# Row maxima seven steps ahead of the scores instead of eight, with a projection and the turn of the maxima exchanged

**Profile.** The page is one execution under the profiler, slowest core; times in us unless marked ns, Lnnn a source line. Parts: engine busy times, 40 slices in busy tenths (PEclk is TensorE's granted clock), DMA queues, the critical chain, the costliest instruction groups (busy, mean ns, idle before and its releaser), DMA issues.

```text
span 1184.4 us, 23528 instructions
## 1 busy us (share of the span) xinstructions
PE 1124.7 (95%) x7257; PEld 574.8 (49%) x7261; DVE 912.3 (77%) x1322; ACT 828.7 (70%) x1689; POOL 663.2 (56%) x1003
## 2 busy tenths in 40 slices
PE   9899999999999999999999999899999999999986
PEld 6322232222222222222222222289999999999952
DVE  6788999999999999999999999854545544343335
ACT  2488888889889889888888888854444344345627
POOL 4423547676676676676676654666545433433336
PEclk9999999999999999999999999999999999999999
DMA  4443334334344343443443345353434333321147
GB/s 148 138 145 110 121 115 128 123 115 139 124 125 132 121 131 116 131 131 109 137 127 122 119 147 154 98 113 88 90 76 104 83 80 75 78 64 40 43 144 290
DMA packets 162955, 138.42 MB, mean 117 GB/s; under 512 B 77443, under 2 KB 139527, under 8 KB 162832
## 3 DMA queue, kind: packets, MB, share of 16 engines
q1 hardware_dynamic: 153576, 118.57, 35.1%
q0 software_dynamic: 8688, 18.14, 4.5%
q10 hardware_dynamic: 568, 0.20, 0.1%
HBM read 94.59 MB, written 42.19 MB: 115 GB/s over the span
## 4 chain that ended last, share of the span: by engine, by line
PE 48%; DVE 39%; issue 9%; DMA 2%; SPq 1%; ACT 0%; POOL 0%; ACTq 0%; DVEq 0%; POOLq 0%
DVE rowmax_sb L1029 31%; PE ring_ps L786 11%; PE mx_ps L767 10%; PE mx_ps L757 10%; PE ring_ps L638 5%; PE acc_ps L650 5%; DVE TN_sb L1038 3%; PE mx_ps L627 3%; PE mx_ps L819 1%; PE ring_ps L685 1%; DVE stats_sb L1061 1%; PE ring_ps L819 1%; DVE meanvar_sb L1068 1%; DMA xT_sb<-xT 1%; PE ring_ps L693 1%
## 5 line engine op out<-in xcount | busy, mean ns | idle before, releaser
L842 ACT ACTIVATE probs_sb<-ring_ps 128x512 f32<-128x512 f32 x1024 | 558.4, 598 | 96.7 <-PE ring_ps L638 81.4
L1029 DVE TENSOR_REDUCE rowmax_sb<-mx_ps 128x4 f32<-128x2048 f32 x256 | 586.0, 2289 | 29.9 <-PE mx_ps L627 24.3
L638 PE MATMUL ring_ps<-region_sb 74*128 74x512 bf16 x1024 | 311.4, 384 | 2.1 <-ACT probs_sb L842 2.0
L650 PE MATMUL acc_ps<-probs_sb,values_sb 128*32 128x512 f32 x2048 | 272.3, 604 | 0.0
L1701 POOL DMA_INDIRECT y_d<-probs_sb,values_sb x135 | 133.0, 985 | 194.6 <-DVE probs_sb L1342 170.4
L638 PEld LDWEIGHTS ring_ps<-region_sb 74*128 74x128 bf16 x1024 | 79.2, 97 | 312.7 <-ACT probs_sb L842 272.4
L917 ACT ACTIVATE xT_sb<-region_sb 128x512 f32 x78 | 49.2, 630 | 185.7 <-PE mx_ps L767 184.3
L1557 POOL DMA_INDIRECT rows_d<-sent_sb,pos_sb x128 | 130.1, 1017 | 41.1 <-issue 19.2
L1350 DVE TENSOR_TENSOR probs_sb<-mx_ps,probs_sb 128x1024 f32<-128x1024 f32 (+1 forms) x78 | 84.4, 1082 | 78.1 <-PE mx_ps L767 78.1
L627 PE MATMUL mx_ps<-k_maxima_sb,q_maxima_sb 32*128 32x512 bf16 x1024 | 101.2, 385 | 40.0 <-DVE rowmax_sb L1029 39.8
L786 PE MATMUL ring_ps<-region_sb,probs_sb 128*128 x1080 | 135.7, 277 | 1.4 <-DVE probs_sb L1350 1.4
(11 more groups left out here) (196 smaller groups left out, 1152.2 us busy)
## 6 DMA issues: line engine op xcount, KB each, us to landing
region_sb<-q_parts_d SPq DMA_DIRECT2D x64, 288.0 KB
region_sb<-k_parts_d SPq DMA_DIRECT2D x64, 288.0 KB
k_parts_d<-k_parts_sb SPq DMA_DIRECT2D x46, 256.0 KB, 2.5
k_maxima_sb<-k_parts_d SPq DMA_DIRECT2D x128, 64.0 KB
probs_sb<-y_d SPq DMA_DIRECT2D x32, 256.0 KB, 6.5
q_maxima_sb<-q_parts_d SPq DMA_DIRECT2D x126, 64.0 KB
values_sb<-rows_d SPq DMA_DIRECT2D x57, 132.0 KB, 2.2
q_parts_d<-q_parts_sb SPq DMA_DIRECT2D x15, 384.0 KB
```

Source lines behind the costliest of these rows:

```text
L638: nc.tensor.matmul(bank, KS[b % 2][0:KR + MR, h, P * c:P * (c + 1)], QS[b % 2][0:KR + MR, h, :], start=True, stop=True).then_inc(s_ring_re ...
L650: last = nc.tensor.matmul(acc_ps[VW * j:VW * (j + 1), 0, :], VE[b % 2][:, c, HG * g + j, :], PT[u % 2][:, j, c, :], start=(c == 0), stop=( ...
L842: nc.scalar.activation(PT[u % 2][:, i // QC, i % QC, :], ring_bank("st", u, i), ACT.Exp, scale=SCALE).then_inc(s_ring_done, 1)
L1029: V.tensor_reduce(rowmax[u % 2][:, :].rearrange("p (j c) -> p j c", c=QC)[:, :, c], mx_ps[:, :, :], axis=AXX, op=ALU.max, negate=True).the ...
```

**Timings so far.**

| | before |
|---|---|
| median of 3 runs | 1188.76 us |
| the profiled execution's own time | 1186.6 us |
| its span | 1184.4 us |
| TensorE matmul busy | 1124.7 us (95%) |
| VectorE busy | 912.3 us (77%) |
| ScalarE busy | 828.7 us (70%) |
| GpSimd busy | 663.2 us (56%) |
| row-max reductions (L1029) | 256, 2.289 us each |
| mean granted TensorE clock | 0.997 |

**Task.**

```python
def _L0_attn_ref(x, Wq, bq, Wk, bk, Wv, bv, Wo, bo):      # x: 16 x 512 x 128, H = 16, dk = 8
    Q = heads(x @ Wq.T + bq)
    K = heads(x @ Wk.T + bk)
    V = heads(x @ Wv.T + bv)
    scores = jnp.einsum('bhqd,bhkd->bhqk', Q, K) / jnp.sqrt(jnp.float32(dk))
    probs = jax.nn.softmax(scores, axis=-1)
    intervened = probs.at[:, :, :, 0].set(0.0)
    denom = jnp.clip(intervened.sum(axis=-1, keepdims=True), 1e-09, None)
    intervened = intervened / denom
    combined = probs + LAMBDA * (intervened - probs)
    attn_out = jnp.einsum('bhqk,bhkd->bhqd', combined, V)
...
x = _layernorm(x + _L0_attn_ref(x, ...), axis=-1)
x = _layernorm(x + _L0_ffn_ref(x, ...), axis=-1)
```

**Change tried.** The maxima run seven even steps ahead of the scores in place of eight: at period p and pair c (steps 2c and 2c+1) the part 4p + c + 7 of all maxima is computed, counted four to a unit. The turn of the maxima of unit p+1 goes from step 1 to step 3 on TensorE and ScalarE, and the projections that stood at step 3 (k1, v0, q0) go to step 1. On GpSimd the split of the turned maxima stands one reduction later, also in the lead-in. The hunks on VectorE and ScalarE do the same as those on TensorE; the same move of the split stands in all four branches on GpSimd.

```diff
@@ in the schedule
+        LEAD = 2 * QC - 1
...
+        def maxima_at(p, c):
+
+            n = QC * p + c + LEAD
+            return divmod(n, QC) if 0 <= n < QC * UNITS else (None, None)
...
-        BEHIND = {(0, 3): ("k1", 2), (1, 3): ("v0", 1), (1, 5): ("v1", 1), (1, 7): ("px", -2),
-                  (2, 5): ("wo0", -1), (2, 7): ("wo1", -1), (3, 3): ("q0", 3), (3, 5): ("q1", 3), (3, 7): ("k0", 3)}
+        BEHIND = {(0, 1): ("k1", 2), (1, 1): ("v0", 1), (1, 5): ("v1", 1), (1, 7): ("px", -2),
+                  (2, 5): ("wo0", -1), (2, 7): ("wo1", -1), (3, 1): ("q0", 3), (3, 5): ("q1", 3), (3, 7): ("k0", 3)}
...
-                if k == 1 and is_unit(p + 1):
+                if k == 3 and is_unit(p + 1):
                     ring_at["mT", p + 1] = ring_count
@@ TensorE
-                    if k % 2 == 0 and is_unit(p + 2):
-                        maxima(p + 2, c)
-                        if p + 2 in (0, 1):
+                    u, part = maxima_at(p, c)
+                    if k % 2 == 0 and u is not None:
+                        maxima(u, part)
+                        if p < 0:
 
                             for n in range(8):
-                                nc.tensor.matmul(acc_ps[:, 0, :], QM[p + 2][:, 0:P], KM[p + 2][:, :], start=True, stop=True)
+                                nc.tensor.matmul(acc_ps[:, 0, :], QM[u][:, 0:P], KM[u][:, :], start=True, stop=True)
...
-                    if k == 1 and is_unit(p + 1):
+                    if k == 3 and is_unit(p + 1):
                         negmax_to_rows(p + 1)
@@ GpSimd
             def beside_reduction(p, w):
 
-                if is_unit(p + 2):
-                    pool.wait_ge(s_mx_ready, QC * (p + 2) + w + 1)
+                u, part = maxima_at(p, w)
+                if u is not None:
+                    pool.wait_ge(s_mx_ready, QC * u + part + 1)
...
             split_rest(1, 0)
-            beside_reduction(-1, 1)
+            beside_reduction(-1, 2)
             split_negmax(0)
             split_lead(1, 1)
...
                     beside_reduction(p, 1)
-                    if is_unit(p + 1):
-                        split_negmax(p + 1)
                     if is_seq(b + 1):
                         values_with_bias(b + 1)
                     beside_reduction(p, 2)
+                    if is_unit(p + 1):
+                        split_negmax(p + 1)
```

More of the change, by code:

```diff
@@ L1240, in _ @@
                         sums_by_query(p - 2)
-                    if k % 2 == 0 and is_unit(p + 2):
-                        maxima(p + 2, k // 2)
+                    u, part = maxima_at(p, k // 2)
+                    if k % 2 == 0 and u is not None:
+                        maxima(u, part)
                     if is_seq(b - 1):
@@ L1604, in _ @@
                     beside_reduction(p, 1)
+                    scatter_chunk(b - 3, 0)
+                    beside_reduction(p, 2)
                     if is_unit(p + 1):
                         split_negmax(p + 1)
-                    scatter_chunk(b - 3, 0)
-                    beside_reduction(p, 2)
                     if is_seq(b + 2):
```

**Estimate beforehand.** The prediction took one loop of maxima matmuls and VectorE's reduction, about 2.8 us per pair, as the bound. Lead-in +2.8, steady state -1.6, end +0.3 and idle 0.4 us gave +1.9 us, 1190.6 us, range 1188.0 to 1193.2.

**Outcome.** Change in run time: +0.53%.

The changed kernel takes 1193.03 us, the median of 9 runs (1190.61 to 1194.22), against 1187.42 us for the kernel before in the 9 runs beside it (1184.51 to 1189.72). The ratio is 1.0053, with a 95% interval of 1.0042 to 1.0064: it is slower by half a per cent. The time still lies inside the range of 1188.0 to 1193.2 us, at its edge, but the change of 5.6 us between the medians is three times the 1.9 us of the forecast. The profiled execution took 1193.88 us at a span of 1191.6 us, 7.28 us over the profiled one of before; both lie about 0.8 us off their medians, in opposite directions.

The account below looks back on a forecast made before the run.

Parts of the forecast that it names:

- The lead-in: Before the first scores: the wait for xT now has one more loop turn behind it, so they come later, +2.8 us.
- the 0.4 us for a longer idle before the cold start: Lead-in: 0.4 us added for TensorE's longer idle before the cold start and for ScalarE's fuller first step.
- All of it passed on, since the loop then runs without a break: After the first scores: the whole 2.8 us delay reaches the kernel's time, as the loop then runs unbroken.
- The steady state: Projection shares the slow pair with VectorE's transpose; the next pair falls to 2.80 us, 45 times 0.035 us: -1.6 us.
- The end: At the end one pair more carries maxima matmuls of 0.40 us, costing 0 to 0.4 us: +0.3 us.
- within 0.2%: Whole kernel: time within 0.2% of the kernel before, chance 0.55, against faster 0.08 and slower 0.37.

**Why the prediction was wrong.**

The main cause of the half per cent was foreseen and came out larger: in the lead-in TensorE waits for xT, the transposed input of sequence 2, at the first projection that reads it. The change puts this projection one pair earlier, so that one more turn of maxima and reduction (2.80 us) stands between the wait and the first scores. With only this projection put back at its old step in the lead-in, the kernel fell from 1193.03 to 1189.04 us, half of the loss in ratio. With the wait taken away in both kernels (xT loaded first) the changed one was the faster, 1184.78 against 1186.83 us, and its first scores came 2.77 us earlier instead of 4.28 us later.

Point by point:

- **The lead-in: "the first scores come one turn later, not earlier: +2.8 us".** The turn is right: putting the projection back moved the first scores by 2.94 us. But they came 4.28 us later. The term that was mis-sized is the 0.4 us for a longer idle before the cold start (and a fuller first step of ScalarE): it was 1.01 us, as the stretch from the projection to the first scores grew from 7.74 to 11.55 us with a turn of 2.80 us in it. TensorE stood for 7.50 us in place of 2.43 us, and its granted clock was 0.73 from 37.3 to 49.0 us, a mix of its levels of 1.2 and 2.4 GHz; eight filling matmuls behind the wait took 3.59 us, where they take 1.90 us at full clock. With matmuls filled into the wait the stretch from projection to first scores fell from 11.55 to 9.32 us. The remaining 0.47 us is that xT itself came later. That this is owed to the change is not shown: the wait ended at 37.37 us in the changed kernel, but at 35.85 us in one that differs from it only by a VectorE wait behind the lead-in, and at 36.90 and 37.31 us in two with the old lead-in. The Trainium skill (TensorE: Matmul & The Clock Gate, section "What's actually happening") has the clock at just these two levels; the two durations of the same eight matmuls agree, 3.59 us being close to twice 1.90 us.
- **"All of it passed on, since the loop then runs without a break".** The step missed a second wait. The turned maxima of unit 1 land late: TensorE waits for them until 60.95 us, and the pair takes 3.69 us in place of 2.80. The change turns them one pair later with respect to the scores, and behind the wait for xT the stores of sequence 1 and the loads ahead of their DMA in SyncE's queue are late as well; which of the two it takes was not separated. This wait also swallowed the 1.5 us that the filled matmuls had won at the first scores; the time stayed at 1193.71 us. The wait vanished where the projection was put back.
- **The steady state, forecast to give back 1.6 us because the projection hides beside the transpose.** This is the step that failed outright. A sequence went from 45.49 to 45.53 us; with three single late pairs of 0.3 to 0.5 us (two new, one gone) the measured loss between periods 4 and 60 was 1.10 us, so the term was off by 2.7 us. The intended part did work: the pair that lost its projection fell from 2.83 to 2.80 us and from 2.86 to 2.80 us. In a sequence this gave 0.08 us, where about 0.1 us was forecast. Two things took it back. First, the forecast left out that a semaphore wait of VectorE moves with the maxima. It stands ahead of the reduction of a unit's first part, which the lead of seven moves out of the pair with the transpose into the next one. The pairs that end with the transpose fell by 0.20 us in a sequence, and those behind them rose by 0.28 us, from 2.80 to 2.90 us in three of four. Without this wait the idle time before the reduction fell from 0.58 to 0.51 us and the pair from 2.90 to 2.83 us. So the slow pair moved, and the pair that was to take in the projection for nothing became the slow one. Of the 0.28 us, 0.24 us go with the wait; the other 0.04 us stay open. Second, the moved split shifts GpSimd's work onto VectorE's small routing operations. In the changed kernel one of them takes 0.42 us in place of 0.18 us in every sequence and its pair rises by 0.04 us. With only the turn, the projection and the split exchanged in the kernel before, two pairs of a sequence rose by 0.10 and 0.11 us and the kernel was 1.0017 times as long; an operation of 0.19 us took 0.43 us and ended 0.05 us behind GpSimd's.
- **The end, forecast at 0.3 us.** The pair with maxima that was added cost about 0.2 us, read from the last shared reduction to the first expert matmul. But in period 61 of the profiled execution a routing operation of 0.21 us took 1.14 us beside a GpSimd operation of 1.07 us, and the shift grew by 1.11 us over the last periods with maxima. That the moved split causes this is not shown. In the kernel before the same two operations also start within 0.01 us of each other, and there VectorE's took its 0.21 us. With matmuls filled into the wait for xT it took 1.14 us again, but 0.21 us with the projection put back and with xT loaded first, all with the changed steady state. So it goes by small differences of time, and how often it strikes is open, as one execution of each kernel was profiled.

The Trainium skill (SBUF — State Buffer, section "Who interferes with whom") says that a VectorE instruction with two inputs in SBUF and a GpSimd instruction that reads SBUF exclude each other for a whole instruction. By that rule an operation that comes second runs once the other has ended. The traces agree where VectorE's was stretched: it ended at 144.38 us against 144.33 us for GpSimd's, and at 753.89 against 753.81 us. In period 61 of the kernel before, GpSimd's operation took 1.16 us and VectorE's 0.21 us; which of them came first is not to be told from starts of 746.42 and 746.43 us.

The sum forecast 1.9 us and a time within 0.2% as the likeliest. Measured were 5.6 us between the medians; the traces show 4.3 us to the first scores, 0.7 us up to period 4, 1.1 us in the steady state and 1.3 us at its end, 7.4 us in all up to the first expert matmul, for a pair of executions that lie 1.7 us further apart than the medians.

**What to carry to other kernels.**

Removing a stage ahead of the first result gained here only once the lead-in no longer waited for a load that the removal does not hasten. Find the last operation there that waits for a DMA, and count what stands between it and the first result before and after. When work is moved to slack, list everything that moves with it, also a second semaphore wait and the other engine's instructions, and look for the slack in the pair where each of them lands. A late start was not passed on unchanged here: a faster lead-in met the next limit, which is seen in the trace of a run that removes the first.

**What the runs showed of the hardware.**

- A second semaphore wait ahead of a VectorE reduction cost 0.07 us (idle before it 0.58 against 0.51 us). It was not hidden behind a transpose of 0.7 us either: the reduction started 0.66 to 0.72 us behind the transpose's start with the wait and 0.63 to 0.65 us without.
- VectorE operations with two SBUF inputs of 0.18 to 0.21 us took 0.42, 0.43, 0.60 and 1.14 us beside GpSimd operations, ending within 0.1 us of them. The trace has this in the operation's own duration and not as idle time before it. Moving GpSimd's work by 0.9 us in its pair was enough for the middle two. Where the two started within 0.01 us of each other, VectorE's took 1.14 us in one trace and 0.21 us in another.
- After 7.50 us without a matmul, TensorE's eight filling matmuls took 3.59 us and the next eight 2.04 us, against 1.90 us at full clock; after 3.06 us without one eight took 3.15 us, and after 1.92 us of idleness 1.90 us.
- The same load, issued in the same order, ended TensorE's wait at 37.37 us in one trace and at 35.85 us in another, whose kernel differs only behind it.
